# A macaron layer (experts, attention, experts) on one core: six last row sums moved to GpSimd, last products and outputs reordered, the first zeros sent earlier

## The diff under test

In lap 1, `combine` of tiles 17, 18, 22, 26, 29 and 30 (rows 1, 2, 6, 10, 13, 14 of x) goes from VectorE to GpSimd, and VectorE's order of the rest is arranged anew. The last `down` works by slices of the hidden size (mi) in the outer loop instead of by token tiles, so that it can begin when the first slice's low part is there. SyncE issues all sixteen loads of zl first and then all outputs; outputs wait on the counter of the engine that sums their tile. In lap 0, ScalarE issues the fourth quarter of the zeros behind mask_out(0) and not behind silu(6), and the second chunk is normalised before a weight conversion (ScalarE) and before the low part of the first (VectorE). The amount of computation and of data moved is the same.

```diff
--- before.py
+++ after.py
@@ -241,6 +241,8 @@
         block = ctx.enter_context(nc.Block())
 
         CONSTS = 12
+        POOL_TILES = [*range(8, 16), 17, 18, 22, 26, 29, 30]
+        DVE_TILES = [i for i in range(2 * NT) if i not in POOL_TILES]
         shared = ((raw_r, [rw[:, :, k * E:(k + 1) * E] for k in range(2)], "in_r"), (raw_g, [t[:] for t in gw], "in_g"),
                   (raw_u, [t[:] for t in uw], "in_u"), (raw_d, [t[:] for t in dw], "in_d"))
         qk_codes, qk_scales = raw_cs[:, 0, :, :], raw_cs[:, 1, :, :]
@@ -343,9 +345,19 @@
                                   [u[:, d, ch * CH:(ch + 1) * CH] for u in xT], d == 0, d == DC - 1)
                 ins.then_inc(q["gu_done"], 1)
 
+            def last_down(c):
+                for mi in range(SM):
+                    pe.wait_ge(q["hlo_done"], SM * c + mi + 1)
+                    for t in range(4):
+                        ins = mm3(pe, tb[t // 2][:, (t % 2) * D:(t % 2 + 1) * D], [u[:, mi, t * P:(t + 1) * P] for u in hT],
+                                  [u[:, mi, :] for u in dw], mi == 0 and t % 2 == 0, mi == SM - 1 and t % 2 == 1)
+                        if mi == SM - 1 and t % 2 == 1:
+                            ins.then_inc(q["down_done"], 1)
+
             def down(c):
                 lap = c // NCH
-                pe.wait_ge(q["hlo_done"], SM * (c + 1))
+                if c < 2 * NCH - 1:
+                    pe.wait_ge(q["hlo_done"], SM * (c + 1))
                 if c == 0:
                     pe.wait_ge(q["lo_done"], 2 * NCH)
                     pe.wait_ge(q["p_lo"], 4)
@@ -356,6 +368,9 @@
                     pe.wait_ge(q["x_added"], 2 * c)
                 if c % NCH == 1:
                     pe.wait_ge(q["ehid_done"], NG * (lap + 1))
+                if c == 2 * NCH - 1:
+                    last_down(c)
+                    return
                 for t in range(4):
                     o = tb[t // 2][:, (t % 2) * D:(t % 2 + 1) * D]
                     for mi in range(SM):
@@ -1084,8 +1099,8 @@
             job(0)
             zero_out(0)
             high(0)
+            normalise(1)
             job(1)
-            normalise(1)
             zero_out(1)
             job(2)
             zero_out(2)
@@ -1106,6 +1121,7 @@
             hidden_high(1)
             exp_weights(0)
             mask_out(0)
+            zero_out(3)
             hidden_high(2)
             silu(3)
             hidden_high(3)
@@ -1114,7 +1130,6 @@
             hidden_high(4)
             hidden_high(5)
             silu(6)
-            zero_out(3)
             silu(7)
             gathered(0)
             gathered(1)
@@ -1561,7 +1576,8 @@
 
             def add_shared(c):
                 if c == 2 * NCH - 1:
-                    dve.wait_ge(q["x_done"], NT + 8)
+                    dve.wait_ge(q["x_done"], len(DVE_TILES))
+                    dve.wait_ge(q["xp_done"], len(POOL_TILES))
                 for o in range(2):
                     dve.wait_ge(q["down_done"], 2 * c + o + 1)
                     i = (4 * c) % NT + 2 * o
@@ -1714,8 +1730,8 @@
             statistics(0)
             shift(0)
             statistics(1)
+            shift(1)
             low(0)
-            shift(1)
             low_job(0)
             statistics(2)
             statistics(3)
@@ -2067,18 +2083,19 @@
             add_shared(5)
             combine(16)
             hidden(28)
-            for n in range(17, 21):
-                combine(n)
+            combine(19)
+            hidden(29)
+            combine(20)
+            combine(21)
+            combine(23)
             add_shared(6)
-            hidden(29)
-            combine(21)
-            combine(22)
+            combine(24)
             hidden(30)
-            combine(23)
-            combine(24)
+            combine(25)
             hidden(31)
-            for n in range(25, 32):
-                combine(n)
+            combine(27)
+            combine(28)
+            combine(31)
             add_shared(7)
 
         @block.gpsimd
@@ -2137,14 +2154,18 @@
                                         in_=y[G % YS][:], in_offset=None).then_inc(z_out[G % YS], 16)
 
             def combine(I):
-                zi = z[I % ZS]
-                pool.wait_ge(z_in[I % ZS], 16 * (I // ZS + 1))
+                lap, i, n = I // NT, I % NT, POOL_TILES.index(I)
+                zi = (z[I % ZS], zl[i])[lap]
+                if lap == 0:
+                    pool.wait_ge(z_in[I % ZS], 16 * (I // ZS + 1))
+                else:
+                    pool.wait_ge(zl_in[i], 16)
                 pool.tensor_tensor(zi[:, 0:2 * D], zi[:, 0:2 * D], zi[:, 2 * D:4 * D], ALU.add).then_inc(q["zp_chain"], 1)
-                pool.wait_ge(q["zp_chain"], 2 * (I - 8) + 1)
+                pool.wait_ge(q["zp_chain"], 2 * n + 1)
                 pool.tensor_tensor(zi[:, 0:D], zi[:, 0:D], zi[:, D:2 * D], ALU.add).then_inc(q["zp_chain"], 1)
-                pool.wait_ge(q["zp_chain"], 2 * (I - 8) + 2)
-                pool.wait_ge(q["x_added"], 2 * (I // 4 + 1))
-                pool.tensor_tensor(x[:, I, :], x[:, I, :], zi[:, 0:D], ALU.add).then_inc(q["xp_done"], 1)
+                pool.wait_ge(q["zp_chain"], 2 * n + 2)
+                pool.wait_ge(q["x_added"], 2 * (NCH * lap + i // 4 + (0 if I >= 2 * NT - 4 else 1)))
+                pool.tensor_tensor(x[:, i, :], x[:, i, :], zi[:, 0:D], ALU.add).then_inc(q["xp_done"], 1)
 
             def scale_weights(p, part):
                 n = 2 * p + part
@@ -2321,8 +2342,20 @@
             gather(31)
             for n in range(25, 32):
                 scatter(n)
-            for n in range(24, 32):
-                hidden_low(n)
+            hidden_low(24)
+            hidden_low(25)
+            hidden_low(26)
+            hidden_low(27)
+            combine(17)
+            combine(18)
+            combine(22)
+            hidden_low(28)
+            hidden_low(29)
+            combine(26)
+            hidden_low(30)
+            hidden_low(31)
+            combine(29)
+            combine(30)
 
         @block.sync
         def _(sp):
@@ -2411,11 +2444,13 @@
                 sp.dma_start(bo[:], a["bo"].partition_broadcast(P)).then_inc(q["in_bo"], 16)
 
             def store_x(i):
+                own, count = (DVE_TILES, "x_done") if NT + i in DVE_TILES else (POOL_TILES, "xp_done")
                 if i < 12:
-                    sp.wait_ge(q["x_done"], 8 + i + 1)
+                    sp.wait_ge(q[count], own.index(NT + i) + 1)
                     sp.wait_ge(q["x_added"], 2 * (NCH + i // 4 + 1))
                 else:
-                    sp.wait_ge(q["x_done"], 8 + NT)
+                    sp.wait_ge(q["x_done"], len(DVE_TILES))
+                    sp.wait_ge(q["xp_done"], len(POOL_TILES))
                     sp.wait_ge(q["x_added"], 2 * (NCH + 3) + (i - 12) // 2 + 1)
                 sp.dma_start(out.rearrange("b (i p) d -> (b i) p d", p=P)[i, :, :], x[:, i, :]).then_inc(q["stored"], 16)
 
@@ -2472,27 +2507,10 @@
             store_weights(1)
             for n in range(22, 32):
                 load(n)
-            for n in range(16, 21):
+            for n in range(16, 32):
                 load_z(n)
-            store_x(0)
-            load_z(21)
-            store_x(1)
-            load_z(22)
-            load_z(23)
-            store_x(2)
-            store_x(3)
-            load_z(24)
-            load_z(25)
-            store_x(4)
-            load_z(26)
-            load_z(27)
-            store_x(5)
-            load_z(28)
-            load_z(29)
-            store_x(6)
-            store_x(7)
-            load_z(30)
-            load_z(31)
+            for n in range(0, 8):
+                store_x(n)
             for n in range(8, 16):
                 store_x(n)
             sp.wait_ge(q["stored"], 16 * NT)
```

## The computation

```python
def moe(x):                                  # 2048 tokens, D = 256, 64 experts, 4 per token
    logits = x @ router_w.T
    _, idx = top_k(logits + router_bias, 4)  # weights: softmax over the 4 picked
    xg = flat[tok_table]                     # 32 slots per expert
    y = (silu(xg @ gate_w.T) * (xg @ up_w.T)) @ down_w.T
    out = zeros_like(flat).at[tok_table].add(y * w_table)
    return out + (silu(flat @ sh_gate.T) * (flat @ sh_up.T)) @ sh_down.T   # shared experts

x = x + 0.5 * moe(layernorm(x))
x = x + attention(layernorm(x))              # 16 heads of 128, 4 batches of 512, 4-bit weights with scales
x = x + 0.5 * moe(layernorm(x))              # the same weights as in the first
```

## Where the time went without the edit

| | before |
|---|---|
| median of 3 runs | 1176.04 us |
| the profiled execution | 1175.36 us, span 1173.6 us |
| TensorE busy | 1087.4 us (93%) |
| VectorE busy | 806.3 us (69%) |
| ScalarE busy | 614.5 us (52%) |
| GpSimd busy | 336.3 us (29%) |
| chain that ended last | TensorE 77%, VectorE 9%, issue 5%, GpSimd 4% |
| stretch 1147 to 1174 us | VectorE busy 21.40, TensorE 12.03, GpSimd 4.36, ScalarE 2.73 us |
| stretch 60 to 80 us | TensorE busy 11.88, GpSimd 11.75, VectorE 5.03 us, DMA share 0.58 |

### Profiler output for the unedited kernel

The page is one execution under the profiler, slowest core; times in us unless marked ns, Lnnn a source line. Parts: engine busy times, 40 slices in busy tenths (PEclk is TensorE's granted clock), DMA queues, the critical chain, the costliest instruction groups (busy, mean ns, idle before and its releaser), DMA issues.

```text
span 1173.6 us, 19528 instructions
## 1 busy us (share of the span) xinstructions
PE 1087.4 (93%) x6986; PEld 915.7 (78%) x6988; DVE 806.3 (69%) x1914; ACT 614.5 (52%) x1314; POOL 336.3 (29%) x268
## 2 busy tenths in 40 slices
PE   4967889999999999999999999999999999986795
PEld 3744677888888888888888888888888888763474
DVE  6922388877777777777777777777777779971248
ACT  5523237655555655565556555555655566532321
POOL 2365548630122023013201310320042001144431
PEclk9978899999999999999999999999999999996797
DMA  9857442110021003103100310110010000345646
GB/s 345 313 191 258 167 162 72 37 41 1 1 108 41 1 1 109 41 1 98 52 1 1 108 42 1 37 41 1 1 37 1 1 1 19 108 160 161 215 162 220
DMA packets 32448, 98.51 MB, mean 84 GB/s; under 512 B 7648, under 2 KB 15072, under 8 KB 30304
## 3 DMA queue, kind: packets, MB, share of 16 engines
q1 hardware_dynamic: 27168, 79.42, 19.5%
q0 software_dynamic: 3072, 9.44, 2.4%
q10 hardware_dynamic: 2112, 8.39, 1.8%
HBM read 68.93 MB, written 28.31 MB: 83 GB/s over the span
## 4 chain that ended last, share of the span: by engine, by line
PE 77%; DVE 9%; issue 5%; POOL 4%; ACT 2%; another core or an unknown queue 2%; DMA 0%; DVEq 0%; ACTq 0%; POOLq 0%
PE b_t L490 9%; PE b_p L107 7%; PE b_p L105 7%; PE b_p L106 7%; PE b_s L105 5%; PE b_s L106 5%; PE b_s L107 5%; PE b_o L105 5%; PE b_o L106 5%; PE b_o L107 5%; PE b_out L107 2%; PE b_out L105 2%; PE b_out L106 2%; PE b_y L429 2%
## 5 line engine op out<-in xcount | busy, mean ns | idle before, releaser
L2181 POOL TENSOR_TENSOR v<-vs,v 128x512 fp32r<-128x512 f32 x64 | 82.2, 1285 | 594.3 <-ACT v L1056 594.3
L1064 ACT ACTIVATE pr<-b_s,nmax 128x512 f32<-128x512 f32 x256 | 175.1, 687 | 111.2 <-DVE junk L1678 68.5
L1678 DVE TENSOR_SCALAR_CACHE_REDUCE junk<-b_s 128x512 bf16<-128x512 f32 x256 | 175.5, 687 | 54.3 <-PE b_s L107 54.0
L1683 DVE TENSOR_TENSOR prT<-b_t,prT 128x512 fp32r<-128x512 f32 x256 | 166.4, 684 | 64.8 <-ACT prT L1071 64.6
L1071 ACT ACTIVATE prT<-b_t 128x512 fp32r<-128x512 f32 x256 | 141.6, 596 | 71.6 <-PE b_t L490 59.0
L1701 DVE SCALAR_TENSOR_TENSOR x<-b_out,rinv,x 128x256 f32<-128x256 f32 x256 | 111.5, 477 | 74.0 <-PE b_out L107 73.7
L490 PE MATMUL b_t<-ident,pr 128*128 128x128 f32 x1024 | 135.5, 272 | 1.1 <-ACT pr L1064 0.9
L490 PEld LDWEIGHTS b_t<-ident,pr 128*128 128x128 f32 x1024 | 118.3, 141 | 13.2 <-ACT pr L1064 1.3
L105 PE MATMUL b_p<-xT,w 128*128 128x512 f32 x256 | 110.2, 430 | 0.0
L105 PE MATMUL b_o<-prT,v 128*128 128x512 f32 x256 | 102.6, 401 | 0.9 <-DVE prT L1683 0.7
L105 PE MATMUL b_s<-kT,qT 128*128 128x512 f32 x256 | 102.4, 400 | 0.5 <-ACT pr L1064 0.5
(11 more groups left out here) (169 smaller groups left out, 2491.4 us busy)
## 6 DMA issues: line engine op xcount, KB each, us to landing
raw<-in_experts SPq DMA_DIRECT2D x32, 768.0 KB, 5.1
raw_cs<-in_heads SPq DMA_DIRECT2D x16, 1024.0 KB, 5.0
zrows<-zero ACTq DMA_DIRECT2D x4, 2048.0 KB, 16.3
z<-zrows SPq DMA_DIRECT2D x16, 512.0 KB, 4.4
zrows<-zero SPq DMA_DIRECT2D x4, 2048.0 KB, 12.2
zl<-zrows SPq DMA_DIRECT2D x16, 512.0 KB, 5.2
rows<-xn SPq DMA_DIRECT2D x8, 512.0 KB, 10.8
x<-in_x SPq DMA_DIRECT2D x4, 512.0 KB, 6.4
```

The source lines that it names most:

```text
L1064: act.activation(pr[u % 2][:, i, :], b_s[i % 2][:], ACT.Exp, bias=nmax[:, u % 2, i:i + 1], scale=SCALE, accum_out=rsum[:, u % 2, i:i + 1]) ...
L1678: dve.tensor_scalar(junk[i % 2][:], b_s[i % 2][:], -SCALE, None, ALU.mult, ALU.min, accum_out=nmax[:, u % 2, i:i + 1]).then_inc(q["nmax_re ...
L1683: dve.tensor_tensor(prT[i % 2][1][:], b_t[i % 2][:], f32(prT[i % 2][0][:]), ALU.subtract).then_inc(q["pt_lo"], 1)
L2181: pool.tensor_tensor(lo, vs[half][:].rearrange("p t f -> p (t f)"), f32(hi), ALU.subtract).then_inc(q["v_lo"], 1)
```

## On the chip

Change in run time: +0.29%.

The changed kernel takes 1178.69 us, the median of 34 runs (1175.7 to 1181.14), against 1174.70 us for the kernel before, measured beside it. The ratio is 1.0029, with a 95% interval of 1.0022 to 1.0036: 3.4 us slower (0.0029 x 1174.7). The two medians lie 4.0 us apart, inside the same interval; one execution of the kernel before that took 3682 us is no part of the ratio.

What follows compares the result with a forecast made beforehand. The prediction took VectorE to bound the kernel's end. From 1176.0 us, +5.5 at the end and -2.5 at the start gave 1179.0; about 0.8 for GpSimd's waits made 1179.8 us, range 1173 to 1185.

Steps and rivals of the forecast that it cites:

- VectorE's part, +5.5 us at the end: End of lap 1: six tiles save VectorE 9.1 us, but GpSimd's additions take 14.6 from it, +5.5 us.
- GpSimd's waits, +0.8 us: GpSimd's queue: tile 26's sum waits for the shared addition, tiles 29 and 30 come last; about +0.8 us.
- The start, -2.5 us: Lap 0: earlier zeros cut TensorE's 5.13 us wait at first gathers by 2, earlier second-chunk normalising gives 0.5; -2.5 us.
- The slices and the order of outputs: End: sliced last down shortens a TensorE tail off the critical path, loads before outputs only reorder transfers; no gain counted.
- The other side: GpSimd's additions mostly meet VectorE's PSUM reads or waits, and the whole 5.13 us goes: 1170 us; faster had chance 0.15.

## Afterwards

### Why the time came out as forecast, and which terms didn't

The forecast was 1179.8 us, 3.8 us above the kernel before; measured were 3.4 us (ratio 1.0029). The direction and the mechanism of the end were right. The closeness of the number is luck: the cost at the end was put too high, a gain at the start was counted that the time doesn't show, and the two errors nearly cancel.

**The cause.** VectorE sets the end, and an addition of it with both inputs in SBUF is held up while GpSimd reads SBUF: its 256-wide additions took 0.83 to 1.41 us beside GpSimd's instead of 0.42. That is what the six tiles cost. With these tiles put back on VectorE, both queues in their old order and all else of the change kept, the ratio was 0.9994 instead of 1.0029, 4.1 us less, and VectorE's last stretch took 34.75 us instead of 36.65. With two of GpSimd's three additions left out it took 27.57 us, at the same work of VectorE. With instructions of about the same length that only write in their place, VectorE's additions beside them went back to 0.42 us and the stretch to 28.6. The Trainium skill says the same in SBUF — State Buffer, Who interferes with whom: a VectorE instruction with two SBUF inputs contends with a GpSimd one that reads SBUF, "not with one that only writes it". The traces agree, with 1.4 us beside a read and 0.42 beside a write, both for a 256-wide addition.

**VectorE's part, +5.5 us at the end: right in kind, too large.** The step was that each GpSimd addition takes its whole length from VectorE, 16.6 us for the six tiles, less 2 that fall beside PSUM reads: 14.6 against 9.1 saved. In the changed kernel both engines, taking turns, finish a tile each in 3.42 us. Alone a VectorE tile took 1.52, so a GpSimd tile costs VectorE 1.9 us, not 2.4. One after the other, 1.52 and 2.88 us (GpSimd's tile with its gaps, in lap 0) would be 4.4, so the reported lengths must overlap in part. Six tiles then cost 11.4 - 9.1 = +2.3 us, and the stretch grew by 1.9.

**GpSimd's waits, +0.8 us: not seen where they were put.** The step was that GpSimd's queue comes late: its sum of tile 26 waits for a shared addition, and tiles 29 and 30 come last. GpSimd did stand 1.6 us for that shared addition, but VectorE never stood for GpSimd at the end of the changed kernel. What did come is another 0.9 us behind VectorE's last instruction: from there to the end of the span are 4.4 us before and with the tiles put back, 5.3 in the changed kernel. In it SyncE waits 1.1 us for TensorE's queue at the end of the queues instead of 0.2. GpSimd ended 1.6 us ahead of VectorE there. With GpSimd's additions cut short, so that GpSimd ended 3.6 us ahead of VectorE, it was 0.2 again; with the writes in their place, where GpSimd ended 1.4 us ahead, 1.3. Why TensorE's queue answers late is open. Stretch and wait together are 2.8 us, inside what the time allows for the tiles (4.1 us, about 2.7 to 5.5 by both intervals).

**The start, -2.5 us: wrong.** The changed kernel with its start undone was as slow as with it (1.0029), and the kernel before with the new start alone as fast as without it (0.9999, 0.9989 to 1.0008, so a gain of over 1.3 us is excluded). The step was that TensorE's wait of 5.13 us at the first gathers is a price of the zeros, and that 2 us of it arrive at the end. The first half fits: ScalarE now copies the first gathered rows 3.85 us after the gather starts instead of 7.7, and before the change the last quarter of the zeros was sent at 61.54 and took 7.7 us to land. No run moves the zeros without the earlier normalising, so the two aren't told apart. The second half failed: three activations later ScalarE stood still until 1.2 us after GpSimd's tenth gather, before the change for 2.0 us and now for 6.2. The work gained ran into a wait that hadn't moved. With that row of gathers cut from ten to six the stall ended 1.1 us after the sixth, and a second one of 2.3 us came beside the other four, so the row of gathers sets its end. By what means is open.

**The slices and the order of outputs: no measurable effect, as forecast.** With them in place and the tiles back, TensorE's last product started 8.0 us before VectorE's last addition instead of 1.3, and the time was that of the kernel before (0.9984 to 1.0003).

**The other side** was forecast at 1170 us, if GpSimd's sums fell beside PSUM reads and the start's wait went whole. It came true in neither half. In size the first wasn't out of reach: without any collision VectorE's stretch would be 9.1 us shorter than before, an estimate from 1.52 us for each tile. But GpSimd's eighteen additions have only six VectorE instructions that read PSUM beside them, of 0.6 to 0.7 us each.

One caution on single traces: the runs with the changed start begin their first gather at 60.0 to 62.3 us though the code up to there is the same. A microsecond is told by the repeated times, or by a stretch measured between two events of the same stage, not by two spans.

### What to carry to other kernels

Before work goes from VectorE to an idle GpSimd, look for places where both now run: a 256-wide addition of 1.4 us among others of 0.42 shows that they hold each other up. Price the pair by its turn (here 3.42 us for two tiles that VectorE alone does in 3.04), not by GpSimd's busy share. GpSimd is a help where VectorE's instructions have an input in PSUM (hidden took 0.68 us beside GpSimd's additions as elsewhere), or with work that only writes.

When a wait is taken away, look at the next one on the same chain and at what ends it. If that event doesn't depend on what was moved (here, the end of a row of gathers), the gain stops there.

### What the runs showed of the hardware

- ScalarE can stand without a semaphore to wait for while GpSimd issues a row of indirect gathers (0.95 us each, every 1.25 us). It went on 1.2 us after the tenth in the changed kernel and, with the row cut to six, 1.1 us after the sixth. In single traces of other runs it was as little as 0.3 us: with the six tiles back on VectorE the tenth gather ended at 72.65 and ScalarE went on at 72.91. What it waited for isn't in the trace.
- VectorE and GpSimd, which hold each other up at such additions, need less than the sum of their reported lengths: 3.42 us for a turn of 1.52 and 2.88.
- GpSimd's write-only index patterns ran beside VectorE's two-operand additions at no cost to either: they took 0.99 us each, 1.02 at the kernel's start, and the additions 0.68 and 0.42.
- SyncE waited 0.8 to 1.1 us longer for TensorE's queue at the end of the queues in the four traces in which GpSimd worked to within 2 us of VectorE's end (1.0 to 1.3 us) than in the four others (0.2). The cause is open.
